# A selective state-space layer inside an eight-layer kernel: the scan's input made by scaling turned columns instead of spreading B

**Profiler page.** How to read it: one execution, slowest core, us unless ns; L and a number is a source line. 1 busy time by engine, 2 the same in 40 slices (tenths; PEclk the granted TensorE clock), 3 DMA queues, 4 the chain that set the end, 5 groups by cost and what they waited for, 6 DMA issues and landing times. The chain is left out here.

```text
span 1838.3 us, 19486 instructions
## 1 busy us (share of the span) xinstructions
PE 1553.3 (84%) x7023; PEld 1001.7 (54%) x7023; DVE 1062.1 (58%) x1848; ACT 520.9 (28%) x954; POOL 323.5 (18%) x221
## 2 busy tenths in 40 slices
PE   7899999999998858989855476566779899998999
PEld 3366776677766424748753122122357455555887
DVE  4466666622324696326316899799634577745444
ACT  0033333310121402112202333333234255553221
POOL 1000000001303001030017066356463000000000
PEclk9999999999899979989987699889989899999999
DMA  5200000402412200114531021112000134101112
GB/s 161 69 18 12 17 11 17 119 0 54 134 58 68 92 0 1 46 67 143 178 123 29 25 68 68 46 57 71 32 15 1 27 95 123 41 3 29 60 58 63
DMA packets 94421, 105.62 MB, mean 57 GB/s; under 512 B 13926, under 2 KB 78042, under 8 KB 94223
## 3 DMA queue, kind: packets, MB, share of 16 engines
q1 hardware_dynamic: 91278, 96.39, 17.3%
q0 software_dynamic: 3072, 8.30, 1.4%
HBM read 83.65 MB, written 14.81 MB: 54 GB/s over the span
## 5 line engine op out<-in xcount | busy, mean ns | idle before, releaser
L1477 PE MATMUL psum<-m_state_c,ident 128*128 128x512 f32 x256 | 131.5, 637 | 69.4 <-POOL m_state_c L953 69.4
L953 POOL TENSOR_TENSOR m_state_c<-m_state,m_c 128x1024 f32<-128x1024 f32 x64 | 150.6, 2354 | 154.2 <-DVE m_state L2558 154.2
L2558 DVE TENSOR_TENSOR_SCAN m_state<-m_decay,psum 128x512 f32<-128x512 f32 x128 | 149.3, 1208 | 4.8
L2655 DVE TENSOR_REDUCE a_max_pieces<-psum 128x4 f32<-128x512 f32 (+2 forms) x176 | 107.8, 639 | 51.7 <-PE psum L1590 30.8
L1959 ACT ACTIVATE a_probT<-psum 128x512 f32<-128x512 f32 (+1 forms) x176 | 97.4, 559 | 89.0 <-PE psum L1617 85.1
L1477 PEld LDWEIGHTS psum<-m_state_c,ident 128*128 128x128 f32 x256 | 45.5, 196 | 134.7 <-POOL m_state_c L953 101.4
L1929 ACT ACTIVATE m_decay<-m_dt,m_A 128x1024 f32<-128x1024 f32 x64 | 73.3, 1148 | 154.1 <-DVE m_state L2558 146.6
L1036 PE MATMUL psum<-ones_bf,ident_bf 128*128 128x512 bf16 x399 | 96.4, 400 | 23.1 <-DVE var_eps L2045 5.8
L892 POOL TENSOR_TENSOR rstd<-var_eps,half_neg 128x4 f32<-128x4 f32 x18 | 20.2, 1122 | 441.8 <-DVE var_eps L2045 441.6
L2265 DVE TENSOR_TENSOR f_h<-f_silu,psum 128x512 f32<-128x512 f32 (+1 forms) x46 | 31.5, 686 | 100.6 <-ACT f_silu L1780 99.9
L1082 PE MATMUL psum<-kT,qT 128*128 128x512 f32 (+3 forms) x256 | 85.0, 454 | 0.0
(11 more groups left out here) (403 smaller groups left out, 3273.1 us busy)
## 6 DMA issues: line engine op xcount, KB each, us to landing
f_fc<-in_L_ffn_fc_w_dram SPq DMA_DIRECT2D x16, 1024.0 KB, 7.9
m_c<-m_c_rows SPq DMA_DIRECT2D x32, 512.0 KB, 3.6
f_share<-f_share_rows SPq DMA_DIRECT2D x32, 256.0 KB, 3.1
f_out_rows<-f_out SPq DMA_DIRECT2D x16, 256.0 KB, 2.2
f_slot_rows<-f_out SPq DMA_DIRECT2D x1, 2560.0 KB, 9.5
f_rows_in<-f_slot_rows SPq DMA_DIRECT2D x10, 256.0 KB, 3.1
wq<-in_L_attn_Wq_dram SPq DMA_DIRECT2D x16, 128.0 KB, 2.3
wkv<-in_L_attn_Wk_dram SPq DMA_DIRECT2D x16, 128.0 KB, 2.3
```

The lines of the kernel that those rows point to most:

```text
L953: pool.tensor_tensor(hc2[c][:], h2[c][:], c_wide[v][:].rearrange("p (b s) -> p b s", b=BATCH), ALU.mult).then_inc(s_hc, 1)
L1477: mm = pe.matmul(bank[2 * c + b], ident[:], hc2[c][:, b, :], start=False, stop=True, skip_group_check=True)
L2558: ins = dve.tensor_tensor_scan(h2[c][:, b], dec2[c][:, b], bank[4 + 2 * c + b], 0.0, ALU.mult, ALU.add)
L2655: dve.tensor_reduce(max_of3[n % 2][:, int(diagonal), t_, heads[0]:heads[-1] + 1], o, AX.X, ALU.max).then_inc(s_max3, 1)
```

**Timings so far.**

| what | value |
|---|---|
| median of 3 runs | 1840.84 us (1836.53 to 1842.69) |
| the profiled execution | 1840.08 us |
| its span | 1838.3 us |
| TensorE busy | 1553.3 us, 84% of the span |
| VectorE busy | 1062.1 us, 58% |
| ScalarE busy | 520.9 us, 28% |
| GpSimd busy | 323.5 us, 18% |

**Reference program.**

```python
xz = einsum('bld,ed->ble', rms_norm(x) * norm_w, in_proj_w)
x_inner, z = split(xz, 2)
u = silu(causal_conv4(x_inner) + conv_b)          # 512 channels
x_ssm = einsum('bld,ed->ble', u, x_proj_w)        # 33 columns: B (16), C (16), dt (1)
dt = softplus(x_ssm[..., -1:] * dt_w[:, 0] + dt_b)
A = -exp(A_log)
def step(h, inp):
    dt_t, B_t, C_t, u_t = inp
    h = exp(dt_t[..., None] * A) * h + (dt_t * u_t)[..., None] * B_t[:, None, :]
    return h, sum(h * C_t[:, None, :], axis=-1) + D_param * u_t
y = scan(step, 0, (dt, B, C, u))
x = x + einsum('ble,de->bld', y * silu(z), out_proj_w)
```

**Change tried.**

- `select`, the three bf16 parts of B and C and the threefold weights go. The projection gives 32 rows (`bc_f`); TensorE turns them once so that B and C stand as columns by token (`bc_cols`).
- In each half TensorE turns delta*u so that tokens lie on the partitions (`turn_input`, 8 turns of 128x128 a tile), and ScalarE copies it to SBUF (`copy_input`, into `duT`).
- For each state the scan's input is made from it: each of the 8 token blocks (128 tokens by 256 channels) is multiplied by the column of B for that block, seven on ScalarE (`scale_input`) and one on VectorE (`scale_last`), into one of two buffers `duB`. TensorE turns the result back, 8 turns a tile (`turn_back`), into the PSUM banks where the spread B was. VectorE's multiplication in PSUM goes; the scan reads what was turned back.
- TensorE's order in the loop is: turn back tile 0 of the next state, add tile 1 of the last state, turn back tile 1 of the next state, add tile 0 of this state. The loops of TensorE and VectorE are written out; GpSimd's stays.
- The softplus runs by channel tile, 1024 wide. In half 1 it starts before half 0's sums are gated: `gated_sums(0)` comes after delta*u, and silu of z (`gate_z(0)`) after Ln. VectorE no longer waits for the stored rows of C.

```diff
-        select = w6.take("m2_select", [96, 2 * STATE, P], BF16)
+        duT = we.take("m2_dtuT", [P, TT, 2 * P])
+        bc_f = we.take("m2_bc_f", [2 * STATE, TOK])
+        bc_cols = we.take("m2_bcT", [P, TT, 2 * STATE])
+        duB = w6.take("m2_b_inputT", [P, 2, TT, 2 * P])
+        SCALED = TT - 1
...
-                ch.step(pool.memset(select[:], 0.0))
-                for c in range(3):
-                    ins = pool.affine_select(select[:], select[:], pattern=[[-1, 2 * STATE], [0, P]], base=-2 * STATE * c,
...
+                def turn_input(half, c):
+                    pe.wait_ge(s_du, DU_0 + 3 * half + c + 1)
+                    for j in range(TT):
+                        mm = pe.transpose(bank[4 + 2 * c + j // 4][:, j % 4 * P:(j % 4 + 1) * P], du2[:, c, j * P:(j + 1) * P], ident[:])
+                    mm.then_inc(s_du_mm, 1)
+                def turn_back(half, n, c):
+                    N = STATE * half + n
+                    if n:
                         pe.wait_ge(s_scan, 2 * N + c - 1)
+                    elif c == 0:
+                        pe.wait_ge(s_du, DU_0 + 3 * half + 3)
                     for b in range(BATCH):
-                        mm = pe.matmul(bank[4 + 2 * c + b], select[:, bass.ds(n, 1), :].rearrange("p a c -> p (a c)"),
-                                       bc2[:, b * SEQ:(b + 1) * SEQ], start=True, stop=True)
+                        pe.wait_ge(s_duB, 2 * N + b + 1)
+                        for j in range(b * ST, (b + 1) * ST):
+                            mm = pe.transpose(bank[4 + 2 * c + b][:, j % ST * P:(j % ST + 1) * P],
+                                              duB[:, n % 2, j, c * P:(c + 1) * P], ident[:])
                     mm.then_inc(s_B_mm, 1)
...
+                    if half:
+                        pe.wait_ge(s_sz, 2)
+                    for c in range(2):
+                        turn_input(half, c)
...
+                    for c in range(2):
+                        turn_back(half, 0, c)
+                    for n in range(STATE):
+                        if n + 1 < STATE:
+                            turn_back(half, n + 1, 0)
+                        if n:
+                            add_state(half, n - 1, 1)
+                        if n + 1 < STATE:
+                            turn_back(half, n + 1, 1)
+                        add_state(half, n, 0)
+                    add_state(half, STATE - 1, 1)
...
+                def scale_input(half, n, b):
+                    N = STATE * half + n
+                    if n == 0:
+                        act.wait_ge(s_duT, DUT_0 + 4 * half + 2 + b + 1)
+                    elif n > 1 and b == 0:
+                        act.wait_ge(s_B_mm, 2 * N - 2)
+                    for j in range(b * ST, min((b + 1) * ST, SCALED)):
+                        ins = act.mul(duB[:, n % 2, j, :], duT[:, j, :], bc_cols[:, j, n:n + 1])
+                    ins.then_inc(s_duB, 1)
+                def copy_input(half, c):
+                    act.wait_ge(s_du_mm, DU_MM_0 + 2 * half + c + 1)
+                    for b in range(BATCH):
+                        act.copy(duT[:, b * ST:(b + 1) * ST, c * P:(c + 1) * P],
+                                 bank[4 + 2 * c + b].rearrange("p (j d) -> p j d", j=ST)).then_inc(s_duT, 1)
+                for half in range(2):
...
+                    if half:
+                        gate_z(0)
+                    for c in range(2):
+                        decay_of(half, 0, c)
+                        copy_input(half, c)
+                    scale_input(half, 0, 0)
+                    scale_input(half, 0, 1)
+                    scale_input(half, 1, 0)
+                    for n in range(STATE):
+                        if n:
+                            decay_of(half, n, 0)
+                        if n + 1 < STATE:
+                            scale_input(half, n + 1, 1)
+                        if n:
+                            decay_of(half, n, 1)
+                        if n + 2 < STATE:
+                            scale_input(half, n + 2, 0)
+                gate_z(1)
...
+                def scale_last(n):
+                    return dve.tensor_scalar(duB[:, n % 2, SCALED, :], duT[:, SCALED, :], bc_cols[:, SCALED, n:n + 1], None, ALU.mult)
+                def state(half, n):
+                    N = STATE * half + n
+                    if n + 1 < STATE:
+                        ch.step(scale_last(n + 1))
                     for c in range(2):
-                        o = psum[:, 4 + 2 * c:6 + 2 * c, :]
                         dve.wait_ge(s_B_mm, 2 * N + c + 1)
-                        dve.tensor_tensor(o, du2[:, c].rearrange("p (b s) -> p b s", b=BATCH), o, ALU.mult).then_inc(s_in_used, 1)
-                        dve.wait_ge(s_in_used, 2 * N + c + 1)
                         dve.wait_ge(s_dec, 2 * N + c + 1)
                         if N:
                             dve.wait_ge(s_hc, 2 * N + c - 1)
                         for b in range(BATCH):
                             ins = dve.tensor_tensor_scan(h2[c][:, b], dec2[c][:, b], bank[4 + 2 * c + b], 0.0, ALU.mult, ALU.add)
                         ins.then_inc(s_scan, 1)
...
+                def gated_sums(half):
+                    dve.wait_ge(s_y_mm, 2 * STATE * (half + 1))
...
                 for half in range(2):
...
+                    for c in range(2):
+                        m = 2 * half + c
+                        ch.step(dve.tensor_scalar(dt2[:, c], dt_raw[:], col_b("L2_attn_dt_w", m), col_b("L2_attn_dt_b", m), ALU.mult, ALU.add))
+                        ch.sync()
+                        dve.scalar_tensor_tensor(du2[:, c], dt2[:, c], -1.0, dt2[:, c], ALU.mult, ALU.min).then_inc(s_sp_arg, 1)
...
+                    for c in range(2):
+                        dve.wait_ge(s_sp_fn, 4 * half + 2 + c + 1)
+                        ch.step(dve.tensor_tensor(t2[:, c], t2[:, c], t3[:, c], ALU.subtract))
+                        ch.sync()
+                        dve.scalar_tensor_tensor(dt2[:, c], dt2[:, c], 0.0, t2[:, c], ALU.max, ALU.add).then_inc(s_dt, 1)
+                        dve.wait_ge(s_dt, 2 * half + c + 1)
+                        dve.tensor_tensor(du2[:, c], dt2[:, c], u2[:, 2 * half + c], ALU.mult).then_inc(s_du, 1)
+                    if half:
+                        gated_sums(0)
+                    dve.wait_ge(s_bc, 2)
+                    dve.wait_ge(s_duT, DUT_0 + 4 * half + 4)
+                    scale_last(0).then_inc(s_du, 1)
+                    for n in range(STATE):
+                        state(half, n)
+                gated_sums(1)
```

More of the change, by code:

```diff
@@ L441, in build @@
         xb2 = w.take("m2_normalised", [P, TT, DM])
-        w.at = here
-        bc_f = w.take("m2_bc_f", [96, TOK])
-        bc_rest = w.take("m2_bc_rest", [96, TOK])
         w.at = here
@@ L1489, in state_space2 @@
                     for c in range(2):
-                        spread(STATE * half, 0, c)
-                    with pe.Fori(0, STATE - 1) as n:
-                        for c in range(2):
-                            spread(STATE * half + n + 1, n + 1, c)
-                            add_state(STATE * half + n, c)
-                    for c in range(2):
-                        add_state(STATE * half + STATE - 1, c)
+                        turn_back(half, 0, c)
[8 more added lines that the diff above has]
+                    add_state(half, STATE - 1, 1)
                     pe.wait_ge(s_scan, 2 * STATE * (half + 1))
@@ L1504, in ternary2 @@
                 pe.wait_ge(s_tern, 3)
-                pe.wait_ge(s_y5, 4)
+                pe.wait_ge(s_y5, 8)
                 pe.wait_ge(s_sz, 4)
@@ L1923, in state_space2, with decay_of, gate_z @@
                         act.activation(u2[:, c - 1], u2[:, c - 1], ACT.Silu, bias=col_b("L2_attn_conv_b", c - 1)).then_inc(s_u, 1)
-                def state(N):
-                    for c in range(2):
-                        if N:
-                            act.wait_ge(s_scan, 2 * N + c - 1)
-                        act.activation(dec2[c][:].rearrange("p b s -> p (b s)"), dt2[:, c], ACT.Exp,
-                                       scale=A2[:, N, c:c + 1]).then_inc(s_dec, 1)
-                for half in range(2):
-                    act.wait_ge(s_sp_arg, 2 * half + 1)
-                    act.activation(du2[:], du2[:], ACT.Exp).then_inc(s_sp_fn, 1)
-                    act.wait_ge(s_sp_arg, 2 * half + 2)
-                    act.activation(tmp2[1][:], tmp2[0][:], ACT.Ln).then_inc(s_sp_fn, 1)
-                    act.wait_ge(s_dt, half + 1)
-                    for N in range(STATE * half, STATE * (half + 1)):
-                        state(N)
+                def decay_of(half, n, c):
+                    N = STATE * half + n
+                    if n:
+                        act.wait_ge(s_scan, 2 * N + c - 1)
+                    else:
+                        act.wait_ge(s_dt, 2 * half + c + 1)
```

(16 more changed lines are left out.)

106 lines of the change are left out of this document (45 added, 61 removed).

**Forecast.** The prediction took VectorE to pace the state loop at 7.07 us a state, with TensorE next at 5.4. Terms -8.8 + 0 - 47.4 - 6.3 = -62.5 us from 1840.84 gave 1778 us, range 1764 to 1806.

**After the run.** The edit saved 3.7% of the run time.

The changed kernel takes 1771.23 us (median of 4 runs, 1767.76 to 1774.03); the kernel before, run beside it, 1841.76. The ratio is 0.9625, 95% interval 0.9603 to 0.9647: faster by about 70 us, where 62.5 were forecast (1778, range 1764 to 1806). The profiled execution took 1774.03 us, span 1771.7, 66.6 us less than before.

A forecast was written before the change was run, and what follows sets the result against it.

The forecast's parts named there:

- select gone: Convolution: first tile no longer held off by GpSimd, 4.67 for 13.48 us, later chain moving up equally: -8.8 us.
- start of half 0: Copy out of PSUM to first scan: split goes, tiled softplus and new chain come: 0, within -2 to +3 us.
- the two loops: State loops of both halves: 88.4 us each against 112.1, at 5.4 us a state: -47.4 us together.
- between the halves: Last scan of half 0 to first of half 1: 25.3 against 31.6 us, -6.3, between -9 and -3.
- tail, behind the last scan: After half 1: the same members as before, so 0.
- the 0.2 us for TensorE's waits: State loop: waits from TensorE's queue order, added to 5.18 us of work for a 5.4 us round.
- the cold start: Start of each loop: TensorE's first states at reduced clock, 2 us a half, between 0 and 8.
- The minimum held back by GpSimd's last product: Between the halves: tile 0's two-tensor minimum waits for that product, done at 4.5 us; -9 if not held back.
- ScalarE as the bound: State loop: ScalarE sets a round of 5.8 us, 13 us slower, total 1791; chance 0.14.
- GpSimd's product gets ahead of the scaling: State loop: scaling waits 2.35 us each state, round 7.2, total 1831 or no change; chance 0.09.
- TensorE at half clock: State loop: TensorE stays at half clock, 10.4 us a state, total 1933; chance 0.04.
- VectorE alone as the pace: State loop: GpSimd and VectorE alone pace, 5.2 us, no cold start: 1767, or 1764 with shortest between-halves time; chance 0.05.

The follow-up runs named there:

- wide weights: Changed kernel with x_proj's weights of B and C 96 columns wide again (three copies side by side): 1768.25 us.
- grouped: Changed kernel with narrow x_proj weights kept, but multiplications of one weight put together, so the width changes 7 times in place of 15: 1770.22 us.
- Warmed: Changed kernel with bf16 multiplications of no use on TensorE where it idles before each loop: 1766.88 us.
- TensorE is lighter: Changed kernel without the addition of the second batch of every state's second channel tile: 1765.48 us.
- Forced each state: Changed kernel with VectorE's scaling of the last block moved between the first tile's two scans, inside GpSimd's product of the other tile: 1806.04 us.
- the extra turns: Changed kernel with four of the sixteen turnings back of each state done twice, into the same place: 1781.25 us.

**Why the prediction was right, point by point.**

| term | forecast | measured | shown by |
|---|---|---|---|
| select gone | -8.8 | -8.8 | select built again: +8.6 |
| weights of 32 columns | no term | +1.74 | wide weights: -1.74; grouped: -1.26 |
| start of half 0 | 0 | -0.35 | copy to first scan 25.43, then 25.08 |
| the two loops | -47.4 | -54.8 | 112.0 and 112.2, then 84.6 and 84.8 |
| between the halves | -6.3 | -7.0 | 31.6, then 24.6 |
| sum in M2 | -62.5 | -69.2 | 313.6, then 244.4 |
| tail, behind the last scan | 0 | -0.1 | last scan to output product 13.77, then 13.71 |

1. *Select.* Right to a tenth for the operation it was read from. "The rest of the chain moves up by it" was not: I checked whether ScalarE delivers, and not TensorE, which I had only for the loop. The edit that narrows the weights got no term, though the diff shows it; it made TensorE the end of this chain. It costs TensorE 15 x 0.16 = 2.4 us, and 1.74 of it comes out; with the wide weights TensorE waits 0.31 us for the last silu, so ScalarE is next there.

2. *The loop.* The bound was named rightly and its work sized rightly: 5.18 by the earlier trace rows, 5.23 measured. The mis-sized term is the 0.2 us for TensorE's waits, which is 0.05, worth 16 x 0.17 = 2.7 us a half. The order written for TensorE works, if narrowly: each scan ends some 0.1 us before the turning that it releases comes up (1089.44 and 1089.55 in the timeline above), so TensorE has hardly any idle time. The other term is the cold start, taken at 2 us a half: a loop of 84.6 is 16 x 5.23 = 83.7 and 0.9 more. Warmed, it is 82.9, so the clock cost 1.7 there, all of it by way of the long scaling (below). What I had for VectorE, 5.2, is 5.06 to 5.10 when TensorE is lighter; what I had for ScalarE, 5.2, is 5.28 with eight blocks, so 4.9 with seven.

3. *Start of half 0.* The chain of turning, copying and scaling costs what the bf16 split had cost, as forecast, but only because the softplus runs by tile; in one piece it would be 5.5 us longer. The steps came 0.2 us (minimum of tile 0) to 0.6 us (delta*u of tile 1, first scan) earlier than by the prices: first scan 25.08 after the copy, forecast 25.7.

4. *Between the halves.* The sum hides two large terms of opposite sign. In the old order, with the new chain, it would take 36.3, 4.7 more than before; the new order takes 11.6 off. The minimum held back by GpSimd's last product was there: it ran 3.25 us (1134.59 to 1137.84) where its like takes 1.23.

5. *The rivals.* ScalarE as the bound fell: it has 0.3 us a state to spare. GpSimd's product gets ahead of the scaling once a loop, at the third state (2.25 and 2.00 us). Forced each state, from another place in the order, it gives a round of 6.66, where I had priced 7.2: the mechanism is real, and a kernel that ran into it would still have been faster than before (1806). TensorE at half clock lasted until about the third state. VectorE alone as the pace was 0.14 us from true; its own numbers add up to 1768, and to 1765 with the transition's best, not to the 1767 and 1764 written there. The whole difference to the forecast, 6.7 us, is -7.4 in the loops, +1.7 at the weights, and -1.1 in the rest: the missing term for the weights hid part of the error in the loops, which is luck.

The long scaling itself has the same cause as the forced one. In half 0:

```profile
1055.63 2.74 PE L1491 MATMUL psum<-m_state_c,ident 128*128 128x512 f32 x4
...
1058.54 2.37 POOL L949 TENSOR_TENSOR m_state_c<-m_state,m_c 128x1024 f32<-128x1024 f32 x1 [2.11 <-PE psum L1491]
```

GpSimd's product starts 0.27 us before the scaling at 1058.81 and ends at 1060.91; the scaling ends at 1061.06, 0.15 behind it. In all nine kernels where it can be read, this distance is 0.14 to 0.16, so the scaling is as long as the product's start makes it. The product waits for TensorE's first additions, and these show the clock. In half 0 they took 2.68 to 2.74 us in the three kernels with a scaling of 2.22 to 2.25, and 1.88 to 1.92 in the four with 1.19 to 1.45; in the two warm ones and with the extra turns, where the turns ahead of them ran at full clock too, they took 1.88 and the scaling 0.57 to 0.58. Less this scaling, half 0's loop is 82.30 to 82.34 us in six kernels, the changed and the warm one among them (82.6 and 82.7 in the two with wide weights, which have a second scaling of 0.56 to 0.57). So in half 0 the half clock comes out in the loop by way of this scaling alone.

What stays open: why the clock was low in the first additions of some kernels and not of others that have nearly the same loop. The runs differ by some 5 us ahead of M2 as well, which no edit here explains.

**What to carry to other kernels.**

When work is moved off the engine that sets a loop's round, add up all engines for the new round: here all four came to lie close together (GpSimd 2 x 2.38 = 4.8, ScalarE 4.9, VectorE 5.1, TensorE 5.2), so the next gain on any one is worth little. Price every line of the diff, the ones that only narrow an operand too: here a small matrix product that alternated weights of 128 and 32 columns paid 0.16 us for each change. VectorE's short scaling between SBUF tiles belongs right behind the scan that GpSimd's next product needs as well, so that it starts first; in the middle of GpSimd's instruction it cost 1.3 us more each time.

**What the runs showed of the hardware.**

- A change between weights of 128 and of 32 columns cost TensorE 0.16 us, from two runs (grouped: 1.26 us for 8 changes; the difference of two starts, 1.05 and 0.98 against 0.86, says 0.12 to 0.19). Between 128 and 96 columns there was no such cost.
- VectorE's one-source scaling in SBUF was held off by GpSimd's product wherever that had started first, and ended 0.14 to 0.16 us behind it, while the scans, which read PSUM, ran beside the same product at their usual length (1.21 us).
- TensorE fell to half clock (0.50, the level of 1.2 GHz) in the 12.5 us of idle time ahead of half 0's turns. From 1050 to 1054 it had a mean of 0.93, from 1054 to 1058, after idle times of 0.86 and 1.12 us between turns, 0.58, and from 1058 on, busy without a gap, 1.00. Filled with bf16 multiplications, the first 6 us of the same idle time had a mean of 0.72 and the rest 1.00.
